# Loading the output stage's inputs during the stages before it, in a graph network on one core

### What is the reference?

```python
x1 = layernorm(x + layer0(x, edges, ...))            # node stage, rows of 256
# GCN: out = D^-1/2 (A + I) D^-1/2 x1 W + b, batch norm over nodes, relu
deg = segment_sum(ones, dst); dinv = rsqrt(deg)
h = x1 @ W
out = segment_sum(h[src] * (dinv[src] * dinv[dst])[:, None], dst) + b
out = relu((out - mean(out, 0)) * rsqrt(var(out, 0) + 1e-5) * gamma + beta)
return layernorm(x1 + out)
```

### Which lines change?

The edge columns (source and target of every edge, 128 x 1568 each) get buffers that live from the node stage to the end, and are loaded at the start of the node stage, between its weights and its bias and vector loads. W, the three column vectors, the degree scales and four groups of x1 rows get buffers that live from the second pass on, and are loaded at its start; the output stage loads only the fifth group of x1, into the place of the first, after the first group's output is stored. x1 has four buffers, the separate output buffers are gone, and the sum, the normalized rows and the store all work in x1's place. The buffer of the turned activations lies in that of the edge columns. In the output stage the loops of SyncE and of VectorE's last norm are written out.

```diff
-def gcn_pass(nc, A, S, K):
+def gcn_pass(nc, A, S, K, L):
...
-        src = M.sb("src", [EP, NSB * KB], I32)
-        rel = M.sb("rel", [EP, NSB * KB])
+        src, rel = L.src, L.rel
...
-                sp.dma_start(src[:, :], A.src_cols).then_inc(setup_in, 16)
-                sp.dma_start(rel[:, :].bitcast(I32), A.dst_cols).then_inc(setup_in, 16)
+                sp.dma_start(L.w[:, :, :], A.gcn_w.rearrange("(k p) n -> p k n", p=128)).then_inc(setup_in, 16)
+                sp.dma_start(L.vec[:, :, :], A.colvecs).then_inc(setup_in, 16)
+                sp.dma_start(L.dinv[:, :], S.dinv.partition_broadcast(128)).then_inc(setup_in, 16)
+                for q in range(L.SLOTS):
+                    sp.dma_start(L.x1[:, q], L.by_group(S.x1, q)).then_inc(setup_in, 16)
...
                 rounds(sp, body)
+                sp.wait_ge(setup_in, 16 * (3 + L.SLOTS))
...
-                pool.wait_ge(setup_in, 32)
-
...
-                v.wait_ge(setup_in, 32)
...
-def nodes_block(nc, A, S, K):
+def nodes_block(nc, A, S, K, L):
...
                     sp.dma_start(t, a.rearrange("(k p) n -> p k n", p=128)).then_inc(weights_in, 16)
+                sp.dma_start(L.src[:, :], A.src_cols).then_inc(edges_in, 16)
+                sp.dma_start(L.rel[:, :].bitcast(I32), A.dst_cols).then_inc(edges_in, 16)
                 sp.dma_start(ff1_b[:, :], A.ff1_b).then_inc(weights_in, 16)
                 sp.dma_start(vecs[:, :, :], A.rowvecs.partition_broadcast(TP)).then_inc(weights_in, 16)
...
                 turns(sp, turn)
+                sp.wait_ge(edges_in, 32)
...
-def output_block(nc, A, S, K, out):
+def output_block(nc, A, S, K, L, out):
...
-        w = M.sb("w", [128, 2, D])
-        vec = M.sb("vec", [128, 3, 2])
-        dinv = M.sb("dinv", [128, N])
+        w, vec, dinv, x1 = L.w, L.vec, L.dinv, L.x1
...
-        act_o = M.sb("act_o", [128, 2, 2, CN])
-        x1 = M.sb("x1", [TP, 2, GT, D])
-        y = M.sb("y", [TP, 2, GT, D])
+        act_o = L.rel[:, 0:4 * CN].rearrange("p (a k n) -> p a k n", a=2, k=2)
...
-                sp.dma_start(w[:, :, :], A.gcn_w.rearrange("(k p) n -> p k n", p=128)).then_inc(weights_in, 16)
-                sp.dma_start(vec[:, :, :], A.colvecs).then_inc(weights_in, 16)
-                sp.dma_start(dinv[:, :], S.dinv.partition_broadcast(128)).then_inc(dinv_in, 16)
-
-                def load(q, slot):
-                    sp.dma_start(x1[:, slot], by_group(S.x1, q)).then_inc(x1_in[slot], 16)
-
-                load(0, 0)
-                load(1, 1)
...
-                    hold(sp, y_ready, q + 1)
-                    sp.dma_start(by_group(out, q), y[:, slot]).then_inc(stored[slot], 16)
-                    if not (isinstance(q, int) and q + 2 >= GROUPS):
-                        load(q + 2, slot)
...
+                for q in range(GROUPS):
+                    sp.wait_ge(y_ready, q + 1)
+                    sp.dma_start(L.by_group(out, q), x1[:, q % L.SLOTS]).then_inc(stored[q], 16)
+                    if q + L.SLOTS < GROUPS:
+
+                        sp.wait_ge(stored[q], 16)
+                        sp.dma_start(x1[:, q % L.SLOTS], L.by_group(S.x1, q + L.SLOTS)).then_inc(x1_in, 16)
+                for q in range(GROUPS):
+                    sp.wait_ge(stored[q], 16)
...
-                pe.wait_ge(weights_in, 32)
...
-                act.wait_ge(weights_in, 32)
...
-                v.wait_ge(dinv_in, 16)
...
-                def last_norm(q, slot):
+                def last_norm(q):
                     link.restart()
-                    hold(v, x1_in[slot], (q - slot + 2) * 8)
-                    if later(q, 2):
-
-                        hold(v, stored[slot], (q - slot) * 8)
+                    rows = x1[:, q % L.SLOTS]
+                    if q >= L.SLOTS:
+                        v.wait_ge(x1_in, 16 * (q - L.SLOTS + 1))
                     for n in range(GC):
                         c = q * GC + n
-                        rows = y[:, slot, 2 * n:2 * n + 2]
+                        both = rows[:, 2 * n:2 * n + 2]
                         v.wait_ge(turned, c + 1)
-                        v.tensor_tensor(rows, x1[:, slot, 2 * n:2 * n + 2], psT[:, (slot + n) % 2], ALU.add).then_inc(added, 1)
+                        v.tensor_tensor(both, both, psT[:, c % 2], ALU.add).then_inc(added, 1)
...
-                        last = v.tensor_scalar(y[:, slot, t], y[:, slot, t], mv1[:, t, 0:1], rstd1[:, t:t + 1], ALU.subtract, ALU.mult)
+                        last = v.tensor_scalar(rows[:, t], rows[:, t], mv1[:, t, 0:1], rstd1[:, t:t + 1], ALU.subtract, ALU.mult)
...
+                for q in range(GROUPS):
+                    last_norm(q)
...
+        L.SLOTS = 4
+        L.by_group = lambda dram, q: dram.rearrange("(g t p) c -> g p t c", t=10, p=TP)[q]
+        with ExitStack() as late:
+            Q = Parts(nc, late, "late_")
+            L.src = Q.sb("src", [EP, NSB * KB], I32)
+            L.rel = Q.sb("rel", [EP, NSB * KB])
+            nodes_block(nc, A, S, K, L)
+            L.w = Q.sb("w", [128, 2, D])
+            L.vec = Q.sb("vec", [128, 3, 2])
+            L.dinv = Q.sb("dinv", [128, N])
+            L.x1 = Q.sb("x1", [TP, L.SLOTS, 10, D])
+            gcn_pass(nc, A, S, K, L)
+            output_block(nc, A, S, K, L, out)
```

More of the change, by code:

```diff
@@ L1514, in nodes_block @@
         GAT_B, LL_G, LL_B, LG_G, LG_B, L2_G, L2_B, FF2_B = range(8)
-        weights_in, rank_ready = (M.sem(n) for n in ("weights_in", "rank_ready"))
+        weights_in, rank_ready, edges_in = (M.sem(n) for n in ("weights_in", "rank_ready", "edges_in"))
         stored = [M.sem(f"stored{i}") for i in range(2)]
@@ L1882, in output_block @@
         psT = M.ps("psT", [TP, 2, 2, D])
-        weights_in, dinv_in, o_done, scaled, o_ready = (M.sem(n) for n in ("weights_in", "dinv_in", "o_done", "scaled", "o_ready"))
+        o_done, scaled, o_ready = (M.sem(n) for n in ("o_done", "scaled", "o_ready"))
         norm_ready, relu_ready, turned, added, y_ready = (M.sem(n) for n in ("norm_ready", "relu_ready", "turned", "added", "y_ready"))
-        x1_in, stored = ([M.sem(f"{n}{i}") for i in range(2)] for n in ("x1_in", "stored"))
+        x1_in = M.sem("x1_in")
+        stored = [M.sem(f"stored{i}") for i in range(GROUPS)]
         link_v, ticks = (M.sem(n) for n in ("link_v", "ticks"))
@@ L1902, in later @@
             return not isinstance(c, int) or c >= n
-        def by_group(dram, q):
-            return dram.rearrange("(g t p) c -> g p t c", t=GT, p=TP)[bass.ds(q, 1)].rearrange("a p t c -> (a p) t c")
         with nc.Block() as block:
@@ L1909, in _ @@
             def _(sp):
-                sp.dma_start(w[:, :, :], A.gcn_w.rearrange("(k p) n -> p k n", p=128)).then_inc(weights_in, 16)
-                sp.dma_start(vec[:, :, :], A.colvecs).then_inc(weights_in, 16)
-                sp.dma_start(dinv[:, :], S.dinv.partition_broadcast(128)).then_inc(dinv_in, 16)
-                def load(q, slot):
-                    sp.dma_start(x1[:, slot], by_group(S.x1, q)).then_inc(x1_in[slot], 16)
-                load(0, 0)
-                load(1, 1)
-                def step(q, slot):
-                    hold(sp, y_ready, q + 1)
-                    sp.dma_start(by_group(out, q), y[:, slot]).then_inc(stored[slot], 16)
-                    if not (isinstance(q, int) and q + 2 >= GROUPS):
-                        load(q + 2, slot)
[L1927 to L1934, removed]
+                for q in range(GROUPS):
[6 more added lines that the diff above has]
+                    sp.wait_ge(stored[q], 16)
             @block.tensor
             def _(pe):
-                pe.wait_ge(weights_in, 32)
                 def product(c, slot):
@@ L2019, in _ @@
                 link.restart()
-                def last_norm(q, slot):
+                def last_norm(q):
                     link.restart()
-                    hold(v, x1_in[slot], (q - slot + 2) * 8)
-                    if later(q, 2):
-                        hold(v, stored[slot], (q - slot) * 8)
+                    rows = x1[:, q % L.SLOTS]
+                    if q >= L.SLOTS:
+                        v.wait_ge(x1_in, 16 * (q - L.SLOTS + 1))
                     for n in range(GC):
                         c = q * GC + n
-                        rows = y[:, slot, 2 * n:2 * n + 2]
+                        both = rows[:, 2 * n:2 * n + 2]
                         v.wait_ge(turned, c + 1)
-                        v.tensor_tensor(rows, x1[:, slot, 2 * n:2 * n + 2], psT[:, (slot + n) % 2], ALU.add).then_inc(added, 1)
+                        v.tensor_tensor(both, both, psT[:, c % 2], ALU.add).then_inc(added, 1)
                         v.wait_ge(added, c + 1)
                         for j in range(2):
-                            last = v.bn_stats(stat1[:, 2 * n + j], y[:, slot, 2 * n + j])
+                            last = v.bn_stats(stat1[:, 2 * n + j], rows[:, 2 * n + j])
                     link(last)
@@ L2085, in build @@
         local_block(nc, A, S, K)
```

(6 more changed lines are left out.)

### What did one profiled run look like?

One profiled execution on the slowest core, in us unless ns is written; L12 is line 12 of the kernel. 1 busy time (PEld: TensorE's weight loads), 2 busy tenths in 40 slices (PEclk: granted clock), 3 DMA queues, 4 the chain that ended last, 5 costly groups with the idle time before them and its releaser, 6 DMA issues. The chain is left out here.

```text
span 5812.1 us, 62070 instructions
## 1 busy us (share of the span) xinstructions
PE 3361.7 (58%) x18569; PEld 2099.4 (36%) x18569; DVE 3065.2 (53%) x6448; ACT 1731.8 (30%) x5389; POOL 3364.0 (58%) x3365
## 2 busy tenths in 40 slices
PE   4895846777777778777355554434433334333343
PEld 3774634444444444443244443222222222222222
DVE  2776844999989989898588884000000000000015
ACT  1443434666656656665122221000000000000012
POOL 1675777666656666666111102777777777777730
PEclk7665567888878888888688886666666666666676
DMA  4334454333333333334111111333333333333332
GB/s 135 94 96 118 130 140 124 99 101 104 103 92 101 103 99 104 100 99 106 45 36 36 36 35 58 104 102 103 102 103 102 103 102 103 103 103 102 103 91 71
DMA packets 296935, 551.43 MB, mean 95 GB/s; under 512 B 110762, under 2 KB 170264, under 8 KB 296141
## 3 DMA queue, kind: packets, MB, share of 16 engines
q0 software_dynamic: 163328, 427.37, 26.8%
q1 hardware_dynamic: 133288, 120.32, 7.6%
HBM read 508.33 MB, written 38.98 MB: 94 GB/s over the span
## 5 line engine op out<-in xcount | busy, mean ns | idle before, releaser
L646 POOL DMA_INDIRECT loc_rows<-proj_rows,loc_src x1568 | 1570.2, 1001 | 897.9 <-issue 557.0
L1353 POOL DMA_INDIRECT gcn_rows<-x_scaled_rows,gcn_src x1568 | 1526.5, 974 | 605.7 <-issue 605.4
L1389 PE MATMUL gcn_psA<-gcn_rows,gcn_sel 128*48 128x256 f32 x3136 | 681.5, 614 | 1236.3 <-issue 1197.1
L1440 DVE TENSOR_TENSOR sums<-sums,gcn_psT 128x96 f32 x196 | 50.0, 255 | 1846.8 <-PE gcn_psT L1376 1846.8
L1389 PEld LDWEIGHTS gcn_psA<-gcn_rows,gcn_sel 128*48 128x48 f32 x3136 | 333.0, 195 | 1477.6 <-issue 1477.6
L1407 ACT COPY gcn_part<-gcn_psA 112x256 f32<-112x256 f32 x196 | 72.9, 372 | 1959.5 <-PE gcn_psA L1389 1959.5
L740 PE MATMUL loc_psA<-loc_rows,loc_sel 128*48 128x261 f32 x3136 | 534.4, 498 | 128.9 <-ACT loc_part L930 125.7
L1215 DVE TENSOR_TENSOR_SCAN loc_h<-loc_decay,loc_state,loc_psB 128x250 f32<-128x250 f32 x800 | 542.4, 720 | 15.2 <-ACT loc_decay L954 7.6
L911 ACT ACTIVATE loc_rows<-loc_rows 128x64 f32<-128x64 f32 x1960 | 499.9, 334 | 0.5
L788 PE MATMUL loc_psY<-loc_hc,ident 128*128 128x500 f32 x800 | 478.6, 684 | 13.4 <-DVE loc_hc L1251 13.4
L740 PEld LDWEIGHTS loc_psA<-loc_rows,loc_sel 128*48 128x48 f32 x3136 | 248.9, 156 | 385.9 <-issue 263.3
(11 more groups left out here) (260 smaller groups left out, 5875.1 us busy)
## 6 DMA issues: line engine op xcount, KB each, us to landing
loc_dstrow<-dst_sel_d SPq DMA_DIRECT2D x392, 96.0 KB
loc_rows<-proj_rows,loc_src POOLq DMA_INDIRECT x1568
gcn_rows<-x_scaled_rows,gcn_src POOLq DMA_INDIRECT x1568
proj_rows<-tab_rows SPq DMA_DIRECT2D x10, 634.8 KB
loc_tscore<-target_scores SPq DMA_DIRECT2D x392, 2.2 KB
tab_xt<-xT_d SPq DMA_DIRECT2D x10, 625.0 KB
loc_xrows<-x_d SPq DMA_DIRECT2D x10, 625.0 KB
loc_xr<-ordered_rows SPq DMA_DIRECT2D x25, 250.0 KB
```

The lines of the kernel that those rows point to most:

```text
L646: pool.indirect_dma_start(rows[:, s % SLOTS, k, 0:ROW], None, S.proj, bass.IndirectOffsetOnAxis(ap=src[:, s * KB + k:s * KB + k + 1], axis ...
L1353: pool.indirect_dma_start(rows[:, s % SLOTS, k, :], None, S.x1d, bass.IndirectOffsetOnAxis(ap=src[:, s * KB + k:s * KB + k + 1], axis=0)). ...
L1389: last = nc.tensor.matmul(lane, sel[:, s % 4, k], rows[:, s % SLOTS, k], start=(k < 2), stop=(k >= KB - 2))
```

### How fast was the old version?

| what | value |
|---|---|
| time, median of 3 (lowest to highest) | 5809.53 us (5809.47 to 5816.17) |
| the profiled execution's own time | 5813.86 us |
| its span in the profile | 5812.1 us |
| GpSimd busy | 3364.0 us (58%) |
| TensorE matmul busy | 3361.7 us (58%) |
| VectorE busy | 3065.2 us (53%) |
| ScalarE busy | 1731.8 us (30%) |
| DMA | 551.43 MB, mean 95 GB/s |

### What was expected?

The prediction took three stage borders and the tail to set what the change can move: 25 + 10 + 8 - 5 = 38 us saved, giving 5771.5 us, between 5762 and 5784.

### Did it help?

Change in run time: -0.71%.

The changed kernel took 5770.94 us (median of 3, 5762.65 to 5778.34) against 5809.53 us; the ratio of the means is 0.9929 with a 95% interval of 0.9915 to 0.9943. The profiled execution, of 5770.94 us, has a span of 5769.2 us. The forecast was 5771.5 us.

A forecast was written before the change was run, and what follows sets the result against it.

The forecast's parts named there:

- The tail gives 25 us: Output stage, tail: with four x1 groups already in SBUF, groups run back to back; end moves from 5812.1 toward 5785, taken as 25 us.
- a load that stands behind a store: Output stage, tail: three groups wait 26.9 us in all for x1 rows; load behind store costs 23.82 us the pair.
- five stores and one load: Output stage, tail: queue carries these at about 11.9 us each, 71.5 us from 5717.87 to 5789; VectorE alone would reach 5785.
- The output stage's front: Output stage, start: VectorE's 16.1 us wait for scales until 5618.13 goes; first product could start near 5604.5, gaining 10 us.
- The second pass's front: Second pass, start: first gather comes 8.4 us after the edge columns' load issue; gathers run without gap, so 8 us are kept.
- The node stage's front: Node stage, start: it starts on its last load, the vectors; edge columns now stand ahead, charged 5 us for transfer alone.
- The strongest way to the other side: Second pass, head: loads of scales and x1 delay gathers by all their 60 us, kernel about 5831 us; overall slower 0.02.

### Why was the prediction right?

The main cause of the 38 us gained is the output stage's tail, with 26 of them: VectorE no longer waits for x1 rows (the first layer's output). It waited 26.9 us in all before and not at all after; the stretch from the first scaling of the output stage to the issue of the last store fell from 180.9 to 153.6 us, and 1.5 us went back at the end.

The forecast was 25 us from the tail, 10 and 8 us from the starts of the output stage and of the second pass, less 5 us at the start of the node stage. Each term came out within about 1 us. That the total lies 0.6 us from the median is luck in part: three runs of the changed kernel lie 15.7 us apart, and 4.25 us of the difference between the two traces lie before the node stage, where the code is the same.

The steps of the forecast, one by one:

1. *The tail gives 25 us, because four groups of x1 are in SBUF when they are needed.* Measured: 27.3 less 1.5, 25.8 us. The output stage changed alone gained 26.7 us by its ratio of 0.9954, and with the tail put back into the changed kernel 28.0 us of waits returned.
2. *The waits come from a load that stands behind a store, about 24 us for the pair.* The price was right, the order in the queue was not the reason, and the sum did not suffer. With the loads on ScalarE's queue, issued at the same moment as the stores, the ratio was 0.9994: the first store, with its load beside it, still took 25.0 us. The limit lay below the queues: transfers of 125 partitions ran at a DMA share (mean busy share of the core's 16 DMA engines) of 0.33 and 111 GB/s, and of 0.32 and 110 GB/s with two queues. Issued as 112 and 13 partitions the same rows ran at 0.87 and 228 GB/s, a pair took some 11 us instead of 24, and the kernel before lost all waits for x1 and took 0.9947 of its time, without another buffer. With the same split the changed kernel's tail is no shorter (153.5 against 153.4 us), so four buffers and faster transfers are two ways to the same gain. The forecast took 11.9 us a transfer as given; the change does not make transfers cheaper, it moves four of the five loads to where nothing waits for them.
3. *Then five stores and one load keep the queue busy to about the time at which VectorE is done.* Right: from the issue of the first store to the end of the span it is 68.9 us, where 71.5 were forecast; the last store is issued at 5754.6 as VectorE ends its last group, and the end comes 14.6 us later, where it came 13.1 us later before; those stores still queue. With the stores split by partitions that end is 7.1 us.
4. *The output stage's front gives 10 us.* Measured 9.9: from VectorE's last instruction of the second pass to the first scaling 16.4 us before and 6.5 after, of which 3.7 are the product itself.
5. *The second pass's front gives 8 us.* Measured 7.0: the first gather starts 1.4 us after the pass's first issue instead of 8.4, and the pass is no longer behind it (2014.8 against 2015.6 us from the first gather on).
6. *The node stage's front costs 5 us.* Measured 4.3 us, so a little over half of what the second pass gained is paid back here. The forecast put that down to the edge columns (source and target of every edge) standing ahead of the vectors, which it took for the last load; in both traces the first rows land 2.2 to 2.4 us behind the vectors. With the edge columns issued behind the stage's own first loads the delay was still there, 24.8 us from the stage's first issue to VectorE's first addition against 20.6 in the kernel before, and 1.8 us of it arose before they were issued. The size was right, the reason is not shown, and the true one is open.
7. *The strongest way to the other side: scales and x1 rows hold up the gathers by 60 us.* It did not happen. In the 60 us from 3580 on, the changed kernel's DMA share was 0.67 at 211 GB/s, the four loads of x1 were issued over 60.3 us, and the gathers went on at 0.95 us each.

The stretch of the changed kernel in which gathers and early loads run together, and one of the same length behind it (start:end us, length, then busy us and instructions of TensorE's matmuls, its weight loads, VectorE, ScalarE and GpSimd, TensorE's granted clock, DMA share, GB/s; the 48 GpSimd instructions of either stretch are the gathers):

```profile
3580.00:3640.00 60.00, 19.70 (x96) 10.67 (x96) 6.38 (x12) 1.86 (x5) 45.68 (x48) 0.59 0.67 211
3660.00:3720.00 60.00, 27.16 (x123) 15.37 (x122) 5.69 (x14) 2.23 (x6) 45.44 (x48) 0.64 0.39 114
```

Both have 48 gathers, with the loads and without them: the transfers took capacity that the gathers had left.

### What carries over to other kernels?

Before a load is moved out of a tail, read the DMA share of the stretch that waits: a share that stands still well below 1 while transfers queue (0.33 here) can mean that they use few engines, and cutting them by partitions (112 and 13 instead of 125) can remove the same waits without another buffer, as it did here. Moving inputs into an earlier stage that leaves DMA capacity can gain what the later stage waited for, as the 9.9 us for the scales here; where the earlier stage begins by waiting for transfers itself, as the node stage did, part of it is paid back there. The gains at separate stage borders added up here (26.7 us for the tail alone and 13.4 us for the early loads without it, by the ratios, 41.2 for both), so each could be priced from its own border.

### What did the runs show of the hardware?

With the tail's loads issued on ScalarE's queue beside the stores on SyncE's, store and load got no more bandwidth: 110 GB/s on two queues, 111 on one, at a DMA share of 0.32 and 0.33. The Trainium skill, "DMA: Bandwidth & Descriptors", section "Issuing engines are not separate DMA queues", says that transfers of all issuing engines run on the same 16 DMA engines; these two shares agree. Transfers of the same rows as 112 and 13 partitions instead of 125 went at 228 GB/s and a share of 0.87. GpSimd's gathers kept their pace, 48 in 60 us, with the early loads beside them (DMA share 0.67, 211 GB/s) and without (0.39, 114 GB/s).
